# MetaFormer block with a recurrent mixer, one core: statistics of the last Wx blocks from other PSUM banks, another order of work in the drain, and the batch norm statistics aggregated in two parts

### Which function is being tuned?

```python
# x: (4, 64, 256, 64) f32
x = x + conv_block(layernorm_over_channels(x))     # 7x7 depthwise, LN, 64->256 GELU 256->64, scale
t = tokens(x)                                      # (4, 16384, 64): 64 channels per token
n = (t - mean(t, -1)) / sqrt(var(t, -1) + 1e-5)
Wx = n @ W.T                                       # (B, T, 64)
Wx = (Wx - mean(Wx, (0, 1))) * rsqrt(var(Wx, (0, 1)) + 1e-5) * gamma + beta   # batch norm, over ALL rows
y_t = sigmoid(Wx_t + y_{t-1} @ V.T)                # a scan over the 16384 tokens
return t + y, turned back to (4, 64, 256, 64)
```

### What does the change do?

Wx of blocks 59 to 62 goes to the four halves of the up banks, which hold no more hidden blocks by then; block 63 uses bank_w again. In the drain TensorE turns t after down and ahead of the factors, VectorE sums t and t squared ahead of normalise, and ScalarE squares t ahead of keep_wx. The statistics of the first 56 blocks are aggregated at the end of slot 64 and those of the last 8 at the end; the two are added by weight.

```diff
@@ -190,6 +190,8 @@
         t_r = sb("t_r", [P, 4, 2 * BT])
         bn_parts = sb("bn_parts", [P, BLOCKS, nc.vector.BN_STATS_DIM])
         bn = sb("bn", [P, 8])
+        bn_early = sb("bn_early", [P, 3])
+        FIRST_PARTS = BLOCKS - 8
         sums = [sb(f"conv_sum{i}", [P, 2 * ROWS2]) for i in range(2)]
         y_total = sb("y_total", [P, FOLD, 2, ROWS2])
         y_few = part[:].rearrange("p c (i q) -> p c i q", i=2)
@@ -226,6 +228,13 @@
         x_square = bank_w[:, 0:SPAN]
         mean_swapped, r_swapped = bank_y[:, 0:SPAN], bank_o[:, 0:SPAN]
         conv_out = [bank[:].rearrange("p (c n) -> p c n", c=2) for bank in bank_h]
+        spare = [bank_h[q][:, g * BLOCK:(g + 1) * BLOCK] for q in range(2) for g in range(2)]
+        SPARE_FROM = BLOCKS - 1 - len(spare)
+
+        def wx_bank(n):
+
+            return spare[n - SPARE_FROM] if isinstance(n, int) and SPARE_FROM <= n < BLOCKS - 1 else bank_w
+
         pre = [bank_h[s // 2][:, (s % 2) * 512:(s % 2) * 512 + ROWS_COLS] for s in range(STREAMS)]
 
 
@@ -658,17 +667,14 @@
                     if has(n):
                         m, t2 = block_cols(n)
                         act.wait_ge(wx_seen, n + 1)
-                        keep_wx(bank_w, m, t2).then_inc(wx_kept, 1)
-
-                if drains(u):
-                    keep_done()
+                        keep_wx(wx_bank(n), m, t2).then_inc(wx_kept, 1)
+
                 n = u - 5
                 if has(n):
                     act.wait_ge(t_summed, n + 1)
                     reused(act, t_summed2, n, 1)
                     nc.scalar.activation(t_square, bank_t[:], ACT.Square).then_inc(t_squared, 1)
-                if not drains(u):
-                    keep_done()
+                keep_done()
                 n = u - 1
                 if has(n) and past(n, 1):
                     keep_y(n, k - 1)
@@ -678,10 +684,11 @@
                     gelu(n, k - 2, 1)
 
             def keep_wx(bank, m, t2):
+                bank = bank[:, 0:BLOCK]
 
                 dst = field[:, 1:1 + B * REGION].rearrange("p (m e f q) -> p m q e f", m=NP, e=2, f=F)
                 return nc.scalar.activation(dst[:, m, bass.ds(t2, BT), :, :],
-                                            bank[:].rearrange("p (t e f) -> p t e f", t=BT, e=2), ACT.Copy)
+                                            bank.rearrange("p (t e f) -> p t e f", t=BT, e=2), ACT.Copy)
 
             slots(act, blocks)
             keep_last = block_cols(BLOCKS - 1)
@@ -958,8 +965,6 @@
                         dve.tensor_tensor(t_norm[:, ring(n, k, 2), :], t_tile[:, ring(n, k, 4), :], bank[:],
                                           ALU.mult).then_inc(t_normed, 1)
 
-                if drains(u):
-                    normalise(bank_y)
                 if has(var_block):
                     dve.wait_ge(t_turned, var_block + 1)
                     dve.tensor_reduce(t_sum[:], wide(bank_t[:]), X, ALU.add).then_inc(t_summed, 1)
@@ -977,8 +982,7 @@
                     spread(var, t_spread)
                     dve.wait_ge(t_spread, var_block + 1)
                     add_eps(var, t_var_ready)
-                if not drains(u):
-                    normalise(bank_t)
+                normalise(bank_y if drains(u) else bank_t)
                 if static == LATE_SUM:
                     sum_conv(1, GROUPS - 1, CONV_RING)
                 if static == LATE_VAR:
@@ -998,15 +1002,26 @@
                 n = wx_block(u)
                 if has(n):
                     dve.wait_ge(wx_done, n + 1)
-                    dve.bn_stats(bn_parts[:, bass.ds(n, 1), :].rearrange("p a s -> p (a s)"), bank_w[:]).then_inc(
-                        wx_seen, 1)
+                    dve.bn_stats(bn_parts[:, bass.ds(n, 1), :].rearrange("p a s -> p (a s)"),
+                                 wx_bank(n)[:, 0:BLOCK]).then_inc(wx_seen, 1)
+                if static == BLOCKS:
+                    dve.wait_ge(wx_seen, FIRST_PARTS)
+                    mean_and_square(bn_early, 0, FIRST_PARTS)
+                    link(dve.tensor_scalar(bn_early[:, 0:2], bn_early[:, 0:2], FIRST_PARTS / BLOCKS, None, ALU.mult))
+
+            def mean_and_square(to, first, last):
+
+                link(dve.bn_aggr(to[:, 0:2], bn_parts[:, first:last, :].rearrange("p n s -> p (n s)")))
+                link(dve.tensor_tensor(to[:, 2:3], to[:, 0:1], to[:, 0:1], ALU.mult))
+                link(dve.tensor_tensor(to[:, 1:2], to[:, 1:2], to[:, 2:3], ALU.add))
+
             slots(dve, blocks)
 
 
             dve.wait_ge(wx_seen, BLOCKS)
-            link(dve.bn_aggr(bn[:, 0:2], bn_parts[:].rearrange("p n s -> p (n s)")))
-            link(dve.tensor_tensor(bn[:, 2:3], bn[:, 0:1], bn[:, 0:1], ALU.mult))
-            dve.tensor_tensor(bn[:, 1:2], bn[:, 1:2], bn[:, 2:3], ALU.add).then_inc(bn_sums, 1)
+            mean_and_square(bn, FIRST_PARTS, BLOCKS)
+            dve.scalar_tensor_tensor(bn[:, 0:2], bn[:, 0:2], 1 - FIRST_PARTS / BLOCKS, bn_early[:, 0:2], ALU.mult,
+                                     ALU.add).then_inc(bn_sums, 1)
             dve.wait_ge(bn_total, 1)
             link(dve.tensor_scalar(bn[:, 2:4], bank_y[:, 0:2], 0.5, None, ALU.mult))
             link(dve.tensor_tensor(bn[:, 4:5], bn[:, 2:3], bn[:, 2:3], ALU.mult))
@@ -1255,9 +1270,12 @@
 
             def wx(n, kk):
                 pe.wait_ge(t_normed, n + 1)
-                reused(pe, wx_seen, n, 1)
-                reused(pe, wx_kept, n, 1)
-                pe.matmul(bank_w[:], w_diag[:], t_norm[:, kk, :], start=True, stop=True).then_inc(wx_done, 1)
+                if n < SPARE_FROM:
+                    reused(pe, wx_seen, n, 1)
+                    reused(pe, wx_kept, n, 1)
+                elif n == BLOCKS - 1:
+                    pe.wait_ge(wx_kept, SPARE_FROM)
+                pe.matmul(wx_bank(n)[:, 0:BLOCK], w_diag[:], t_norm[:, kk, :], start=True, stop=True).then_inc(wx_done, 1)
 
             def down(n, kk):
                 pe.wait_ge(gelu_done, n * 2 + 2)
@@ -1284,14 +1302,18 @@
                 n = wx_block(u)
                 if has(u - 2):
                     up(u - 2, k % 2, 1)
-                if has(n):
-                    turn_factors(n, ring(n, k, 2), bank_y if drains(u) else bank_t, u - 5)
+                if has(n) and not drains(u):
+                    turn_factors(n, ring(n, k, 2), bank_t, u - 5)
                 if has(u - 3):
                     down(u - 3, (k - 3) % 2)
+                if drains(u):
+                    if has(u - 4):
+                        turn_block(u - 4, k % 4, -1)
+                    turn_factors(n, ring(n, k, 2), bank_y, u - 5)
                 if has(n):
                     wx(n, ring(n, k, 2))
-                if has(u - 4):
-                    turn_block(u - 4, k % 4, -1 if drains(u) else n)
+                if has(u - 4) and not drains(u):
+                    turn_block(u - 4, k % 4, n)
 
 
             pe.wait_ge(consts, 4)
```

### Where does the old version spend its time?

One profiled execution on the slowest core, in us unless ns is written; L12 is line 12 of the kernel. 1 busy time (PEld: TensorE's weight loads), 2 busy tenths in 40 slices (PEclk: granted clock), 3 DMA queues, 4 the chain that ended last, 5 costly groups with the idle time before them and its releaser, 6 DMA issues.

```text
span 804.0 us, 16914 instructions
## 1 busy us (share of the span) xinstructions
PE 708.3 (88%) x5791; PEld 393.6 (49%) x5791; DVE 648.8 (81%) x1036; ACT 463.8 (58%) x703; POOL 225.1 (28%) x160
## 2 busy tenths in 40 slices
PE   7679998698989999999999999999999679999900
PEld 6447885367753444444444444444443256566500
DVE  5899989979887777777777777777776778888898
ACT  5444554144467666666666666666666557777800
POOL 2000000000002444344433444334443500069700
PEclk9879999699999999999999999999999979999955
DMA  9767555255533222222223222232222070039985
GB/s 382 294 217 267 149 162 149 73 160 161 161 121 105 81 79 79 98 87 79 79 84 98 82 79 79 84 100 79 79 79 79 28 287 1 0 130 358 340 347 209
DMA packets 43123, 112.68 MB, mean 140 GB/s; under 512 B 6744, under 2 KB 6872, under 8 KB 42296
## 3 DMA queue, kind: packets, MB, share of 16 engines
q1 hardware_dynamic: 43064, 111.82, 41.4%
HBM read 71.86 MB, written 33.55 MB: 131 GB/s over the span
## 4 chain that ended last, share of the span: by engine, by line
PE 75%; DVE 15%; issue 3%; DMA 3%; ACT 2%; SPq 1%; DVEq 0%; ACTq 0%
PE bank_h L1242 15%; PE bank_o L1267 14%; PE bank_h L1158 11%; PE bank_h L1311 10%; PE bank_w L1260 8%; PE bank_t L1253 4%; PE bank_y L1230 3%; PE bank_t L1222 3%; PE bank_h L1171 3%; DVE arena L752 2%; DVE arena L339 2%; DVE field L339 2%; DVE field L770 2%; PE bank_o L1181 2%; DVE bank_h L1029 1%
## 5 line engine op out<-in xcount | busy, mean ns | idle before, releaser
L535 POOL TENSOR_TENSOR t_r<-t_var,half 128x8 f32<-128x8 f32 x64 | 104.7, 1636 | 457.0 <-DVE t_var L945 457.0
L653 ACT ACTIVATE arena<-bank_h,b_all 128x1024 f32<-128x1024 f32 x128 | 135.5, 1119 | 0.0
L1242 PE MATMUL bank_h<-y_t,w_c 64*64 64x512 f32 x1024 | 124.8, 602 | 0.8 <-ACT arena L653 0.8
L1267 PE MATMUL bank_o<-arena,w_s 128*64 128x512 f32 x512 | 124.0, 605 | 0.3 <-ACT arena L653 0.3
L669 ACT ACTIVATE arena<-bank_t 128x512 f32<-128x512 f32 x64 | 38.3, 598 | 134.8 <-DVE t_sum L965 134.6
L996 DVE SCALAR_TENSOR_TENSOR arena<-bank_o,cols,arena 128x512 f32<-128x512 f32 x64 | 48.1, 751 | 81.8 <-PE bank_o L1267 81.7
L1158 PE MATMUL bank_h<-field,arena 64*64 64x256 f32 x1536 | 100.2, 399 | 14.9 <-issue 8.0
L1029 DVE SCALAR_TENSOR_TENSOR bank_h<-field,bn,bank_h 128x256 f32<-128x256 f32 (+1 forms) x228 | 94.5, 463 | 18.0 <-PE bank_h L1311 15.0
L595 ACT ACTIVATE field<-bank_h 128x512 f32<-128x512 f32 (+1 forms) x64 | 38.3, 598 | 101.9 <-PE bank_h L1171 101.5
L1158 PEld LDWEIGHTS bank_h<-field,arena 64*64 64x64 f32 x1536 | 70.5, 141 | 36.5 <-issue 17.3
L683 ACT ACTIVATE field<-bank_w 128x512 f32 (+1 forms) x64 | 73.1, 1142 | 12.2 <-DVE bn_parts L1001 12.2
(11 more groups left out here) (157 smaller groups left out, 1060.3 us busy)
## 6 DMA issues: line engine op xcount, KB each, us to landing
arena<-in_x_blocks SPq DMA_DIRECT2D x64, 256.0 KB, 2.9
t_dram<-arena SPq DMA_DIRECT2D x64, 256.0 KB, 2.9
arena<-in_taps SPq DMA_DIRECT2D x48, 320.0 KB, 4.8
field<-in_xa SPq DMA_DIRECT2D x6, 2080.0 KB, 15.4
arena<-t_dram SPq DMA_DIRECT2D x24, 512.0 KB, 5.5
out<-arena SPq DMA_DIRECT2D x24, 512.0 KB, 4.0
tap_last<-in_taps SPq DMA_DIRECT2D x16, 320.0 KB, 4.3
field<-in_xa SPq DMA_DIRECT2D x8, 520.0 KB, 6.0
```

Source lines behind the costliest of these rows:

```text
L535: pool.tensor_tensor(r, t_var[:, (k - 5) % 4, :], half[:], ALU.pow).then_inc(pool_step, 1)
L653: nc.scalar.activation(hidden[:, kk % 2, q, :], bank_h[q][:], ACT.Gelu_apprx_tanh, bias=b1_all[:, q:q + 1]).then_inc(gelu_done, 1)
L1242: last = pe.matmul(bank_h[q][op, g * BLOCK:(g + 1) * BLOCK], w1_c[gp, q * P + o * C:q * P + (o + 1) * C], y_t[gp, kk, :], start=True, stop ...
L1267: last = pe.matmul(bank_o[g * C:(g + 1) * C, :], w2_s[:, q, :], hidden[:, kk, q, g * BLOCK:(g + 1) * BLOCK], start=(q == 0), stop=(q == 1))
```

### How long did it take before?

| what | value |
|---|---|
| median of 3 runs | 805.14 us |
| profiled execution | 805.81 us, span 804.0 us |
| TensorE busy | 708.3 us (88%) |
| VectorE busy | 648.8 us (81%) |
| ScalarE / GpSimd busy | 463.8 us (58%) / 225.1 us (28%) |
| mean granted TensorE clock | 0.948 |
| bn_stats, L1001 | 64 of 698 ns |
| t from down's bank, L996 | 64 of 751 ns |
| factor's power and its widening on GpSimd, L535 and L538 | 64 of 1636 ns and 64 of 1041 ns |

### What was predicted before the run?

The prediction took the loop as bound by TensorE at 6.26 us a slot and unchanged; in the drain, the last bn_stats 2 to 3 us later less 1.3 us gave about 1 us slower: 806.2 us, range 802.0 to 809.5.

### Faster or slower?

Run time went up by 0.61%.

The changed kernel takes 811.22 us (median of 7; 806.35 to 812.4), the kernel before in the same comparison 805.9 us: a ratio of 1.0061, 95% interval 1.0038 to 1.0084. It is slower by 5.3 us, and outside the range of the prediction, which ended at 809.5.

A forecast was written before the change was run, and what follows sets the result against it.

The forecast's parts named there:

- the sign: Whole kernel: about 1 us slower, with chances 0.02 faster by over 1%, 0.95 within 1%, 0.03 slower by over 1%.
- The early aggregation is free and the late one shorter by 1.3 us: Statistics: early aggregation, about 2.4 us, fits VectorE's 2.29 us wait for factors; 1.3 us less after the last bn_stats.
- The wait for the copies of Wx's single bank is no chain by itself: Drain: Wx's waits for ScalarE's copy, 2.30 and 1.23 us, go, but VectorE sets the pace at 4.40 us.
- A slot of the drain takes 4.9 to 5.2 us and not 4.4, since nothing hides Wx from slot 67 on: Drain: Wx of 1.10 us between normalise and bn_stats; forming t, 0.75 us, hides most in slots 65 and 66 only.
- The clock is low only where it was low before, in the tail: Tail after the last sum of t: granted clock low there, 0.63 on average, with the last Wx at 2.04 us.
- where 2 to 3 had been forecast: End of the drain: the last bn_stats ends about 2 to 3 us later than before.
- The way to a slower end named in the prediction: Drain: clock lost near 625 us, six Wx and ten transpose groups double, some 9 us more, about 816 us; chance 0.03.
- the 1 us forecast: Whole kernel: last bn_stats 2 to 3 us later, less 1.3 us at the end, so about 1 us slower.

### Why the prediction had the sign but not the size

The main cause of the slower time is the new order of work in the drain. With that order put back alone, and the other banks and the early aggregation kept, the kernel took 803.81 us (ratio to the kernel before 0.9976); with the whole change it took 811.22 and, in a second comparison, 809.73 us (1.0061 and 1.0039). The order costs in two ways. Wx now stands on VectorE's chain between normalise and bn_stats, which makes the drain (from the sum of t in slot 64, the last ahead of it, to the scan's first matmul) 2.81 us longer at a full clock: 34.78 against 31.97 us, both with TensorE's gaps filled with extra matmuls that held the clock at 1.00. And without these TensorE's clock falls to its lower level, 1.2 GHz, some 6.5 us earlier than before. With the gaps filled the changed kernel took 804.15 us, 5.6 us less than without; the same filling took 1.8 us off the kernel with the old order (803.81 to 801.99), so about 3.8 of the 5.6 us are due to the new order.

Point by point:

- *The early aggregation is free and the late one shorter by 1.3 us.* Held, nearly. The early one took 1.66 us, 2.25 with its small operations, at a place where VectorE had been idle; with the new order but without it the second sum of t in the drain began 11.77 us after that of slot 64, with it 12.01. From the end of the last bn_stats to the scan's first matmul it was 4.06 us before and 2.53 after, 1.5 us less, of which 0.2 us is a matmul at the higher clock (0.38 us and not 0.59).
- *The wait for the copies of Wx's single bank is no chain by itself.* Held to half a microsecond, in the old order: with the other banks and the early aggregation but that order the last bn_stats ended 30.66 us after the sum of t in slot 64, and before the change 30.68; behind the last sum of t 0.47 us were gained, and ahead of it 0.45 lost. (The wait of 1.23 us, given to blocks 60 to 62, stood ahead of block 63.)
- *A slot of the drain takes 4.9 to 5.2 us and not 4.4, since nothing hides Wx from slot 67 on.* Held in size for slots 65 and 66, 5.15 us each, though there forming t does hide most of Wx (bn_stats waited 0.24 us for it at most). Slot 67, where nothing hides it, took 5.07 us with the clock held up and 6.20 without, because its Wx took 2.08 us and not the 1.10 assumed. (Before, the three steps were 4.40, 4.41 and 3.62 us.)
- *The clock is low only where it was low before, in the tail.* This is the step that failed. It was taken over from the kernel before, where the clock fell near 641 us. In the changed kernel it fell at 634.4 us. Then two Wx that were counted at 1.1 us took 2.08, while the last one, seen at 2.04, took 1.13, as the clock was back by then. The drain came to 37.1 us; with the clock held up it was 34.78, so the low clock costs 2.3 us of the drain alone. The last bn_stats ended 4.0 us later than before where 2 to 3 had been forecast, and the scan began 2.5 us later and not 1. The way to a slower end named in the prediction, a clock that falls early, is what happened, in part: from 634 us and not from 625, with two Wx doubled and not six. It had been given a chance of 0.03 only at its full size, and half of its 9 us already leads past the end of the range.

What the prediction did count was near: the order's cost at a full clock (2.2 us by the medians, 2.8 by the traces) less what the rest of the change brought with the old order (2.1 us by the medians, 1.35 in the drain of the traces) leaves an estimate of 0.1 to 1.5 us, against the 1 us forecast. What it missed is the low clock, 3.8 us by the medians, of which the traces hold a part.

The Trainium skill, page "TensorE: Matmul & The Clock Gate", section "A second HAM failure mode: psum-queue depth-cycling", tells of a kernel in which TensorE idles briefly between groups of matmuls so often that the clock goes back and forth between its two levels. The trace agrees that the clock goes back and forth: between 626 and 634 us TensorE was busy for 4.78 of 8 us in pieces, with a longest gap of 2.1 us (631.8 to 633.9), and after that the granted clock read 0.53, 0.98 and 0.53 in the stretches to 645, 652 and 659 us. With the gaps filled it read 1.00 from 634 to 652 us.

What is not settled: the traced executions of the two kernels (805.81 and 808.19 us) differ by 2.4 of the 5.3 us. The executions of the changed kernel at 810.7 us and above have a lower mean clock (0.940 to 0.942 against 0.943 to 0.950), but none was traced. In the kernel with the new order alone a trace shows one execution in which the clock stayed at 0.50 from 634 us to past the scan's start, so that the last two Wx took 2.05 and 2.04 us; that the slower executions of the changed kernel look so is likely, not shown.

### What carries over to other kernels?

In a drain, where one engine's fixed order sets the pace, don't put a consumer right behind the transfer to another engine and back: between a producer and the use of its answer there should be other work, as the sums of t were before. Count what an order does to TensorE's gaps as well as to the chain: a few more gaps can cost the clock, and that cost comes on top (here about 3.8 us by the medians, beside 2.2 for the longer chain). Where a drain can't be made denser, matmuls whose results nobody reads can hold the clock; here they took 5.6 us off the changed kernel.

### What had not been expected of the hardware

- Extra matmuls that compute nothing of use made a kernel faster: with the old order, the other banks and the aggregation in two parts it took 803.81 us without them and 801.99 with them (ratios to the kernel before 0.9976 and 0.994), with the granted clock at 1.00 through the drain and the scan's first rounds.
- The clock does not follow the busy share of a stretch in a simple way: the kernel before kept a granted clock of 1.00 from 630 to 640 us with TensorE busy for 3.72 of 10 us, while the changed kernel lost it behind the stretch from 626 to 634 us with 4.78 of 8 us.
